# Row gathers with an index bound, and fillers whose index lies past it

## The chip, the cores and the metric

The kernel runs on one core of one Trainium2 chip. The metric is the device time of one execution in microseconds. Before the change it is 12,563.64 us, the median of 3 runs (12,558.11 to 12,564.33).

## What is computed

The reference is a session recommender over a graph. Two layers of graph convolution run over a table of 37,501 nodes with 128 features, with 450,000 weighted edges; then 1024 sessions of 50 items attend over the result, and each session is scored against all nodes.

```python
h = emb; acc = emb
for _ in range(2):
    h = segment_sum(vals[:, None] * h[cols], rows, num_segments=n)   # 450,000 edges
    acc = acc + h
g = acc / 3
hidden = g[items]
seq_hidden = take_along_axis(hidden, alias_inputs[:, :, None], axis=1)
sess = seq_hidden.sum(axis=1)
q = sess @ Wq.T + bq; k = seq_hidden @ Wk.T + bk; v = seq_hidden @ Wv.T + bv
w = softmax(einsum('bd,bld->bl', q, k) / sqrt(128))
select = 12 * normalize(einsum('bl,bld->bd', w, v))
scores = select @ normalize(g).T                                     # 1024 x 37501
```

Here `cols` is an edge's source and `rows` its destination. The kernel's gathers fetch `h[cols]`.

## The kernel before

**Bins, sets and tiles.** The nodes are cut into 147 bins of 256 (`BINS`, `BIN_NODES`). The result table of a layer stays in SBUF (`table`, 128 x 294 blocks x 128 features). The edges come as 128 partitions x 3516 columns and are handled in two sets of 1870 and 1646 columns (`SET_COLS`). Each set is sorted on the chip by a key of 32 bits that is read as a float: the bin's code in the upper byte, the node's place in its bin ("near") in the next byte, the source node in the lower 16 bits. Each set is sorted in 2048 columns (`SORT_COLS`), so there are places left over, and these carry fillers. A filler's weight is 0, so its row adds nothing.

**Two kinds of fillers.** `fill_bins` puts up to 127 fillers into each bin of each set, so that each bin has a multiple of 128 edges and a tile never has two bins. Their key is `bin_key_i`, built at lines 967 to 971, with the partition number (0 to 127) as the source. `make_keys` fills the columns past the edges with `LAST_KEY` plus a number from `filler_i`, an iota at line 516 that spreads them over distinct source rows; they sort behind all bins. What is left of both after the sort are `SET_TILES` = 2016 and 1792 tiles of 128 places, 3808 in all.

**Splitting and saving.** `sort` ends with `split_keys`: line 1165 takes the lower 16 bits as `src_plane`, line 1168 the near numbers. `split_places` makes the place of each tile's bin in the table (three instructions on one partition, lines 1151, 1155 and 1159). ACT saves the planes to HBM in `save_records`, heads first (the first 64 tiles), where line 837 waits for `src_split`. SP starts to load edges for the layer when the heads of set 0 are saved.

**The loop of a layer.** 119 bodies of 32 tiles, in 8 groups of 4 (`q`, `t`). SP loads sources, near numbers, weights and places of 8 tiles at a time (lines 457 and 459). POOL does one indirect DMA for each tile (line 535): 128 rows of 512 bytes by the 128 indices of one column of `edges`, into one of four groups of row buffers. Before a group POOL waits for the edges and for the matmuls that last read that buffer (`products`). DVE makes for each tile a 128x256 matrix `places` that has each edge's weight in its node's column (line 1209). PE multiplies it with the rows (line 636, two matmuls a tile), and DVE adds the product to the bin's 256 nodes in `table` (line 1234, "fold"). The first layer gathers from `emb`, the second from `h1_table` in HBM, which SP writes between the layers.

**What else runs beside it.** The sort of set 0 comes first (to 1085 us). The sort of set 1 runs on DVE between the folds of the first 63 bodies of layer one, with PE for the transposes and ACT for copies. After the two layers the table is normalized, sessions are gathered (line 558) and scored.

The gathers as they stand:

```python
for t in range(QUARTER):
    at = q % 2 * QUARTER + t
    pool.indirect_dma_start(
        rows[:, q % 4 * QUARTER + t, :], None, source,
        bass.IndirectOffsetOnAxis(edges[q // 2][:, at:at + 1], 0),
    ).then_inc(gathered[y][q % 4], 16)
```

Of the kernel before, what the change touches and what calls it, by code (L numbers as in the profile page):

```python
# [7 lines left out]
I32 = mybir.dt.int32  # L8
ALU = mybir.AluOpType
# [34 lines left out]
BIN_SHIFT = 24  # L44
LAST_KEY = float(2 ** 23)


# [128 lines left out]
def bass_graph_session_scores(  # L176
# [13 lines left out]
    with ctx:  # L190
# [86 lines left out]
        same_col = patterns[:, 768:896]  # L277
        FILLERS = SORT_COLS - min(SET_COLS)
        filler_i = in_room(12288 + 896, FILLERS, I32)

# [231 lines left out]
        def _(pool):  # L512
            pool.iota(row_i, [[1, BIN_NODES]], base=0, channel_multiplier=0).then_inc(patterns_made, 1)
            pool.iota(part_i[:, :], [[0, 1]], base=0, channel_multiplier=1).then_inc(patterns_made, 1)
            pool.iota(col8_i, [[0, LOWS], [1, COUNT_COLS]], base=0, channel_multiplier=0).then_inc(patterns_made, 1)
            pool.iota(filler_i, [[1, FILLERS]], base=0, channel_multiplier=N_NODES // P - 4).then_inc(patterns_made, 1)


            def gather_rows(y, source):
                @each_turn(pool, BODIES)  # L520
                def _(i):
                    edges_so_far = held(pool, (i + 1) * 32)
                    uses_so_far = [held(pool, i * 2 + k) for k in range(2)]
                    for q in range(BODY_GROUPS):

                        if y:
                            pool.wait_ge(h1_written, 16)
                        else:
                            pool.wait_ge(heads_saved[0], HEADS)
                        pool.wait_ge(edges_in[y][q // 2], edges_so_far)  # L530

                        wait_past(pool, products[y][q % 4], uses_so_far[q // 4])
                        for t in range(QUARTER):
                            at = q % 2 * QUARTER + t
                            pool.indirect_dma_start(  # L535
                                rows[:, q % 4 * QUARTER + t, :], None, source,
                                bass.IndirectOffsetOnAxis(edges[q // 2][:, at:at + 1], 0),
                            ).then_inc(gathered[y][q % 4], 16)

# [227 lines left out]
        def _(act):  # L767
# [62 lines left out]
            def save_records(z):  # L830
# [5 lines left out]

                act.wait_ge(src_split[z], 1)
                save(0, src_plane[z], head).then_inc(heads_saved[z], 16)
# [109 lines left out]
        def _(dve):  # L948
# [9 lines left out]
            done(dve.memset(ones_f[:, :], 1.0))  # L958
            dve.wait_ge(patterns_made, 4)
            done(dve.tensor_copy(row_f, row_i))  # L960
# [9 lines left out]
            done(dve.tensor_scalar(bin_key_i, bin_key_i, BIN_SHIFT, None, ALU.logical_shift_left))  # L970
            done(dve.tensor_tensor(bin_key_i, bin_key_i, part_i[:, 0:1].to_broadcast([P, BINS]), ALU.bitwise_or))
            done(dve.tensor_scalar(part_x[:, 0:1], part_i[:, :], COUNT_COLS - 1, None, ALU.bitwise_and))
# [49 lines left out]
            def make_keys(z):  # L1022
# [7 lines left out]
                                       ALU.bitwise_or))  # L1030
                done(dve.tensor_scalar(keys[z][0][:, SET_COLS[z]:SORT_COLS], filler_i[:, 0:SORT_COLS - SET_COLS[z]],
                                       LAST_KEY, None, ALU.add))

# [129 lines left out]
            def split_keys(z):  # L1163
                sorted_keys = sorted_of(keys[z][last_keys].bitcast(I32), z)
                dve.tensor_scalar(by_block(src_plane[z]), sorted_keys, 65535, None, ALU.bitwise_and
                                  ).then_inc(src_split[z], 1)
                yield
                dve.tensor_scalar(by_block(near_int[z]), sorted_keys, 16, BIN_NODES - 1,
                                  ALU.logical_shift_right, ALU.bitwise_and).then_inc(near_split[z], 1)
                yield  # L1170
# [299 lines left out]
```

## Time and profile before

| | |
|---|---|
| time, median of 3 runs | 12,563.64 us |
| time of the profiled execution | 12,571.92 us |
| its span | 12,569.7 us |
| POOL busy | 8311.1 us (66%) |
| DVE busy | 7841.2 us (62%) |
| PE busy | 6715.5 us (53%) |
| ACT busy | 1096.3 us (9%) |

The span is the time from the first to the last instruction of the profile, and 2.2 us of the execution lie outside it. Busy time is what an engine's own instructions took; register instructions, waits and branches are not in it. For POOL a gather's busy time is the time in which POOL writes the descriptors, not the time in which the rows travel. "Idle before" is the engine's idle time ahead of an instruction, put down to what ended it; "issue" means that the profile shows nothing that it waited for. An engine that is busy for a large share need not be the one that sets the end, and an engine that waits for nothing but itself, all along a stretch, does.

### The profile page before, as it was taken

The page shows a single profiled execution, that of the slowest core. Times are in us where ns is not written, and L with a number is a line of the kernel's source. Part 1 is how long each engine was busy: PE and PEld are TensorE (multiplying, and loading weights), DVE is VectorE, ACT ScalarE, POOL GpSimd, SP SyncE. Part 2 cuts the span into 40 slices and gives each one's busy share as a digit, 9 for nine tenths or more (in the row PEclk, how much of TensorE's full clock was granted, in tenths as well). Part 3 has the DMA queues.
Part 4 walks back from the last instruction along what each step waited for, and adds up shares of the span by engine and source line. Part 5 has one row for each costly group of instructions (what it writes and reads, how often), then busy time and mean ns, then how long its engine had stood idle before and what let it go on. Part 6 is the DMA issues. An engine that isn't in the chain of part 4 may idle for free.

```text
span 12569.7 us, 127238 instructions
## 1 busy us (share of the span) xinstructions
PE 6715.5 (53%) x33706; PEld 5866.3 (47%) x33706; DVE 7841.2 (62%) x18015; ACT 1096.3 (9%) x1011; POOL 8311.1 (66%) x8024
## 2 busy tenths in 40 slices
PE   3012555555555555555555555555555555554677
PEld 3012444544545555555544555555555555553233
DVE  9998777777777655555555555555555555556343
ACT  2432111111111000000000000000000000002223
POOL 0003888888888777777766777777777777775332
PEclk9855666676666777777777777777777777777788
DMA  0001111111111222222233222222222222225877
GB/s 18 0 0 30 42 41 41 43 44 43 43 43 43 58 53 54 53 54 54 53 83 79 59 59 58 58 58 59 58 58 58 59 58 57 54 54 101 164 181 205
DMA packets 801630, 763.16 MB, mean 61 GB/s; under 512 B 520739, under 2 KB 634020, under 8 KB 801190
## 3 DMA queue, kind: packets, MB, share of 16 engines
q0 software_dynamic: 256512, 525.85, 18.9%
q1 hardware_dynamic: 543202, 229.23, 6.4%
q10 hardware_dynamic: 1732, 5.87, 0.1%
q8 instruction: 86, 1.41, 0.0%
q14 instruction: 98, 0.80, 0.0%
HBM read 562.34 MB, written 198.00 MB: 60 GB/s over the span
## 4 chain that ended last, share of the span: by engine, by line
POOL 42%; issue 20%; PE 15%; DMA 14%; DVE 8%; SPq 1%; ACT 0%; POOLq 0%; DVEq 0%; ACTq 0%
POOL room L535 41%; PE banks L636 12%; DMA room<-h_table,edges 5%; DMA room<-in_emb,edges 5%; DMA out_scores<-room 4%; PE banks L715 2%; DVE table L1111 1%; DVE table L1108 1%; DVE table L1142 1%; DVE table L1145 1%; DVE table L1130 1%; SPq L457 1%; DVE room L1381 0%; DVE room L1383 0%; PE banks L578 0%
## 5 line engine op out<-in xcount | busy, mean ns | idle before, releaser
L636 PE MATMUL banks<-room 128*128 128x128 f32 x30464 | 5745.9, 366 | 4595.4 <-DMA room<-in_emb,edges 2509.0
L636 PEld LDWEIGHTS banks<-room 128*128 128x128 f32 x30464 | 5298.9, 270 | 5041.4 <-DMA room<-in_emb,edges 2466.4
L535 POOL DMA_INDIRECT room<-in_emb,edges x3808 | 4288.8, 1126 | 2263.8 <-DMA tile_place<-tile_places 1103.6
L1234 DVE TENSOR_TENSOR table<-table,banks 128x256 f32 x7616 | 3152.0, 414 | 4007.5 <-PE banks L636 3982.7
L535 POOL DMA_INDIRECT room<-h_table,edges x3808 | 3620.0, 951 | 1234.7 <-issue 1044.3
L1209 DVE TENSOR_SCALAR room<-row_f,edges 128x256 f32<-128x256 f32 x7616 | 3153.6, 414 | 3.3 <-DMA tile_place<-tile_places 3.2
L558 POOL DMA_INDIRECT room<-g_table,room x400 | 401.0, 1003 | 611.8 <-PE banks L697 417.4
L715 PE MATMUL banks<-table,room 128*128 (+1 forms) x1184 | 630.8, 687 | 280.0 <-ACT room L916 230.8
L715 PEld LDWEIGHTS banks<-table,room 128*128 128x128 f32 x1184 | 247.8, 219 | 622.4 <-issue 585.4
L782 ACT COPY room<-room 128x2048 f32<-128x2048 f32 x151 | 286.7, 1898 | 2430.1 <-DVE room L1145 2026.1
L599 PE MATMUL banks<-ident,table 128*128 128x128 f32 x208 | 48.0, 419 | 779.2 <-DVE table L1114 772.2
L879 ACT ACTIVATE room<-table 128x896 f32 (+1 forms) x42 | 39.8, 949 | 4790.0 <-DVE table L1234 4781.5
L599 PEld LDWEIGHTS banks<-ident,table 128*128 128x128 f32 x208 | 40.6, 222 | 785.4 <-issue 454.9
L1411 DVE COPY room<-banks 128x1024 f32<-128x1024 f32 x48 | 58.8, 1225 | 493.7 <-DMA out_scores<-room 388.4
L782 ACT COPY table<-table 128x2048 f32<-128x2048 f32 x151 | 286.7, 1899 | 651.7 <-DVE table L1145 482.9
L916 ACT COPY room<-banks 128x1024 f32<-128x1024 f32 (+1 forms) x248 | 246.4, 1002 | 655.1 <-DMA out_scores<-room 456.2
L864 ACT COPY room<-room 128x50 int32<-128x50 int32 (+1 forms) x10 | 2.1, 219 | 2419.8 <-DVE room L1295 2419.8
L1108 DVE TENSOR_TENSOR table<-table 128x1024 int32<-128x1024 f32 (+2 forms) x204 | 204.1, 1011 | 8.8 <-ACT table L797 5.7
L1111 DVE TENSOR_TENSOR table<-table 128x1024 f32<-128x1024 f32 (+2 forms) x204 | 204.6, 1014 | 0.0
L1114 DVE TENSOR_TENSOR table<-table 128x1024 f32<-128x1024 f32 (+2 forms) x204 | 204.5, 1013 | 0.0
L1111 DVE TENSOR_TENSOR room<-room 128x1024 f32<-128x1024 f32 (+1 forms) x185 | 201.9, 1100 | 0.0
L1108 DVE TENSOR_TENSOR room<-room 128x1024 int32<-128x1024 f32 (+1 forms) x185 | 201.6, 1099 | 0.0
(182 smaller groups left out, 2568.0 us busy)
## 6 DMA issues: line engine op xcount, KB each, us to landing
out_scores<-room SPq DMA_DIRECT2D x288, 512.0 KB, 2.7
room<-in_emb,edges POOLq DMA_INDIRECT x3808
room<-h_table,edges POOLq DMA_INDIRECT x3808
h_table<-table SPq DMA_DIRECT2D x1, 18816.0 KB, 67.9
room<-in_emb SPq DMA_DIRECT2D x98, 192.0 KB, 2.6
g_table<-table SPq DMA_DIRECT2D x1, 18816.0 KB, 67.8
edges<-sorted_edges SPq DMA_DIRECT2D x952, 12.0 KB
tile_place<-tile_places SPq DMA_DIRECT2D x952, 0.0 KB
```

The source lines that it names most:

```text
L457: sp.dma_start(edges[h][:, :].rearrange("p (w t) -> p w t", w=PLANES), sorted_v[:, :, tiles]).then_inc(edges_in[y][h], 16)
L535: pool.indirect_dma_start(rows[:, q % 4 * QUARTER + t, :], None, source, bass.IndirectOffsetOnAxis(edges[q // 2][:, at:at + 1], 0),).then_ ...
L558: pool.indirect_dma_start(seq_part(parity, x)[:, l, :], None, g_table, bass.IndirectOffsetOnAxis(group_items[parity][:, x * PART + l:x * P ...
L636: last = pe.matmul(product_ps(q, t)[:, h * DIM:(h + 1) * DIM], places[:, (q % 2) * QUARTER + t, h * P:(h + 1) * P], rows[:, q % 4 * QUARTE ...
L715: last = pe.matmul(banks[:, 2 * k + h, 0:w], select_t[parity], table[:, bass.ds(col + 512 * h, w)], start=True, stop=True)
L782: act.copy(vals[z][(s + 1) % 2], vals[z][s % 2]).then_inc(vals_copied[z], 1)
L916: act.copy(out_stage[k][:, 0:width], pair(k)[:, 0:width]).then_inc(taken[k], 1)
L1108: dve.tensor_tensor(above, a, b, ALU.is_lt if w else ALU.is_gt).then_inc(sort_step[z], 1)
L1111: dve.tensor_tensor(d if w else c, a, b, ALU.min).then_inc(sort_step[z], 1)
L1114: highest = dve.tensor_tensor(c if w else d, a, b, ALU.max)
L1209: return dve.tensor_scalar(places[:, (q % 2) * QUARTER + t, :], row_f, e[:, HALF_TILES + at:HALF_TILES + at + 1], e[:, 2 * HALF_TILES + at ...
L1234: dve.tensor_tensor(into, into, product_ps(q, t), ALU.add).then_inc(folds[y] if t < QUARTER - 1 else folded[y][q % 4], 1)
```

## The change

The gathers of both layers get a bound, `N_NODES - 1`: an index past it is skipped without an error, and nothing is copied for its row. The fillers now carry `NO_ROW` = 65535 as their source, in `bin_key_i` and behind `LAST_KEY`, so that they lie past the bound. `split_keys` gets one more instruction, which brings partition 0 of `src_plane` down to at most `N_NODES - 1`, so that each tile has one row that is gathered; it waits for the instruction before it, and ACT now waits for both. The iota of `filler_i` is gone, and with it one count of `patterns_made`. The session gathers of line 558 stay as they are.

```diff
@@ -43,6 +43,7 @@
 LOW_BINS = 74
 BIN_SHIFT = 24
 LAST_KEY = float(2 ** 23)
+NO_ROW = 2 ** 16 - 1
 
 
 QUARTER = 4
@@ -275,8 +276,6 @@
                                       patterns[:, 480:480 + BINS].bitcast(I32))
         col8_i = patterns[:, 640:768].bitcast(I32)
         same_col = patterns[:, 768:896]
-        FILLERS = SORT_COLS - min(SET_COLS)
-        filler_i = in_room(12288 + 896, FILLERS, I32)
 
         prod = patterns[:, :].rearrange("p (l d) -> p l d", d=DIM)
         picked_i = room[:, 12288 + PART * DIM:12288 + PART * DIM + S + 2 * LENGTH].bitcast(I32)
@@ -513,7 +512,6 @@
             pool.iota(row_i, [[1, BIN_NODES]], base=0, channel_multiplier=0).then_inc(patterns_made, 1)
             pool.iota(part_i[:, :], [[0, 1]], base=0, channel_multiplier=1).then_inc(patterns_made, 1)
             pool.iota(col8_i, [[0, LOWS], [1, COUNT_COLS]], base=0, channel_multiplier=0).then_inc(patterns_made, 1)
-            pool.iota(filler_i, [[1, FILLERS]], base=0, channel_multiplier=N_NODES // P - 4).then_inc(patterns_made, 1)
 
 
             def gather_rows(y, source):
@@ -535,6 +533,7 @@
                             pool.indirect_dma_start(
                                 rows[:, q % 4 * QUARTER + t, :], None, source,
                                 bass.IndirectOffsetOnAxis(edges[q // 2][:, at:at + 1], 0),
+                                bounds_check=N_NODES - 1, oob_is_err=False,
                             ).then_inc(gathered[y][q % 4], 16)
 
 
@@ -834,7 +833,7 @@
                 def save(w, x, tiles):
                     return act.dma_start(sorted_v[:, w, at + tiles.start:at + tiles.stop], x[:, tiles].bitcast(I32))
 
-                act.wait_ge(src_split[z], 1)
+                act.wait_ge(src_split[z], 2)
                 save(0, src_plane[z], head).then_inc(heads_saved[z], 16)
                 act.wait_ge(near_split[z], 1)
                 act.copy(near_plane[z], near_int[z]).then_inc(near_turned[z], 1)
@@ -956,7 +955,7 @@
             dve.memset(zeros_b, 0.0).then_inc(constants_made, 1)
             done(dve.memset(no_f[:, :], 0.0))
             done(dve.memset(ones_f[:, :], 1.0))
-            dve.wait_ge(patterns_made, 4)
+            dve.wait_ge(patterns_made, 3)
             done(dve.tensor_copy(row_f, row_i))
             done(dve.tensor_copy(part_f[:, :], part_i[:, :]))
             done(dve.tensor_scalar(ident[:, :], row_f[:, 0:P], part_f[:, 0:1], None, ALU.is_equal))
@@ -968,7 +967,7 @@
             done(dve.scalar_tensor_tensor(out=bin_key_i, in0=row_i[:, 0:BINS], scalar=1.0, in1=bin_step_i,
                                           op0=ALU.add, op1=ALU.add))
             done(dve.tensor_scalar(bin_key_i, bin_key_i, BIN_SHIFT, None, ALU.logical_shift_left))
-            done(dve.tensor_tensor(bin_key_i, bin_key_i, part_i[:, 0:1].to_broadcast([P, BINS]), ALU.bitwise_or))
+            done(dve.tensor_scalar(bin_key_i, bin_key_i, NO_ROW, None, ALU.bitwise_or))
             done(dve.tensor_scalar(part_x[:, 0:1], part_i[:, :], COUNT_COLS - 1, None, ALU.bitwise_and))
             done(dve.tensor_scalar(part_x[:, 1:2], part_i[:, :], 3, None, ALU.logical_shift_right))
             done(dve.tensor_copy(part_xf[:, :], part_x[:, :]))
@@ -1028,8 +1027,7 @@
                 done(dve.tensor_scalar(key_high[:, cols], key_high[:, cols], 16, None, ALU.logical_shift_left))
                 done(dve.tensor_tensor(keys[z][0][:, 0:SET_COLS[z]].bitcast(I32), key_high[:, cols], src[:, cols],
                                        ALU.bitwise_or))
-                done(dve.tensor_scalar(keys[z][0][:, SET_COLS[z]:SORT_COLS], filler_i[:, 0:SORT_COLS - SET_COLS[z]],
-                                       LAST_KEY, None, ALU.add))
+                done(dve.memset(keys[z][0][:, SET_COLS[z]:SORT_COLS], LAST_KEY + NO_ROW))
 
             HC = HIGHS * COUNT_COLS
 
@@ -1162,7 +1160,10 @@
 
             def split_keys(z):
                 sorted_keys = sorted_of(keys[z][last_keys].bitcast(I32), z)
-                dve.tensor_scalar(by_block(src_plane[z]), sorted_keys, 65535, None, ALU.bitwise_and
+                dve.tensor_scalar(by_block(src_plane[z]), sorted_keys, NO_ROW, None, ALU.bitwise_and
+                                  ).then_inc(src_split[z], 1)
+                dve.wait_ge(src_split[z], 1)
+                dve.tensor_scalar(src_plane[z][0:1], src_plane[z][0:1], float(N_NODES - 1), None, ALU.min
                                   ).then_inc(src_split[z], 1)
                 yield
                 dve.tensor_scalar(by_block(near_int[z]), sorted_keys, 16, BIN_NODES - 1,
```

## Rows read from the trace of the kernel before

**Rows 1.** Page, part 1: engine, busy us, share of span, instructions.

```profile
span 12569.7 us, 127238 instructions
...
PE 6715.5 (53%) x33706; PEld 5866.3 (47%) x33706; DVE 7841.2 (62%) x18015; ACT 1096.3 (9%) x1011; POOL 8311.1 (66%) x8024
```

**Rows 2.** Page, part 4: the chain that ended last, by engine and by line.

```profile
POOL 42%; issue 20%; PE 15%; DMA 14%; DVE 8%; SPq 1%; ACT 0%; POOLq 0%; DVEq 0%; ACTq 0%
...
by line: POOL room L535 41.2%; issue 20.5%; PE banks L636 11.8%; DMA room<-h_table,edges 5.0%; DMA room<-in_emb,edges 4.7%; DMA out_scores<-room 3.7%; PE banks L715 1.9%; DVE table L1111 1.4%; DVE table L1108 1.4%; DVE table L1142 1.3%; DVE
```

**Rows 3.** Groups of POOL: line, op, count, busy us, mean ns, idle before it.

```profile
L535 POOL DMA_INDIRECT room<-in_emb,edges x3808 | 4288.8, 1126 | 2263.8 <-DMA tile_place<-tile_places 1103.6 <-issue 1062.6 <-PE banks L636 97.5
L535 POOL DMA_INDIRECT room<-h_table,edges x3808 | 3620.0, 951 | 1234.7 <-issue 1044.3 <-PE banks L636 115.8 <-DMA tile_place<-tile_places 74.6
...
L516 POOL IOTA room<- 128x402 int32 x1 | 0.5, 453 | 0.0
...
L514 POOL IOTA part_i<- 128x1 int32 x1 | 0.1, 123 | 0.0
```

**Rows 4.** Timeline from 7000 us: start, duration, engine, line, idle before.

```profile
7002.16 0.94 POOL L535 DMA_INDIRECT room<-h_table,edges  x1 [0.30 <-issue]
...
7003.40 0.95 POOL L535 DMA_INDIRECT room<-h_table,edges  x1 [0.30 <-issue]
...
7015.89 0.94 POOL L535 DMA_INDIRECT room<-h_table,edges  x1 [0.30 <-PE banks L636]
```

**Rows 5.** Line 535 alone, 7000 to 11400 us: ns min/median/max, idle until.

```profile
L535 POOL DMA_INDIRECT room<-h_table,edges x3506: 940/944/1315, 6999.7 to 11399.5; - x195
...
  issue: 961.1, 3154
  PE banks L636: 107.3, 352
```

**Rows 6.** Line 535 alone, whole span: durations, first and last start.

```profile
L535 POOL DMA_INDIRECT room<-in_emb,edges x3808: 940/944/3337, 1105.6 to 6553.6; - x191
L535 POOL DMA_INDIRECT room<-h_table,edges x3808: 940/944/1315, 6629.1 to 11408.2; - x191
```

**Rows 7.** Line 535 alone, 4300 to 6550 us.

```profile
L535 POOL DMA_INDIRECT room<-in_emb,edges x1797: 940/944/1076, 4300.0 to 6549.8; - x200
```

**Rows 8.** Line 1165 alone, the split of the sorted keys: durations, starts.

```profile
L1165 DVE TENSOR_SCALAR room<-room x1: 1675/1675/1675, 4204.8 to 4204.8; 128x1792 int32<-128x1792 int32 x1
```

**Rows 9.** Busy time of each engine in two windows, clock, DMA share.

```profile
core 0: us, PE busy (x) PEld busy (x) DVE busy (x) ACT busy (x) POOL busy (x), PEclk, DMA share, GB/s
...
2000.00:3000.00 1000.00, 535.66 (x2722) 494.68 (x2723) 741.18 (x1540) 115.96 (x107) 807.10 (x634) 0.67 0.18 43
...
7000.00:8000.00 1000.00, 580.46 (x3190) 535.02 (x3188) 559.21 (x1620) 0.00 (x0) 757.06 (x798) 0.77 0.24 59
```

**Rows 10.** Waits: who for whom, us in total, times, longest us.

```profile
POOL room L535 <- issue: 2106.9, 6914, 0.3
...
POOL room L535 <- DMA tile_place<-tile_places: 1178.2, 2, 1103.6
...
POOL room L535 <- PE banks L636: 213.3, 700, 0.3
```

**Rows 11.** Timeline from 1084 to 1106 us, around the first gather.

```profile
1084.93 2.20 DVE L1165 TENSOR_SCALAR room<-table 128x2016 int32<-128x2016 int32 x1
...
1089.19 2.30 DVE L1151 TENSOR_SCALAR room<-table 1x2016 int32<-1x2016 int32 x1
...
1091.53 1.20 DVE L1155 TENSOR_SCALAR table<-room 1x2016 int32<-1x2016 int32 x1
...
1105.57 1.25 POOL L535 DMA_INDIRECT room<-in_emb,edges  x1 [1103.63 <-DMA tile_place<-tile_places]
```

**Rows 12.** Line 558 alone, the session gathers.

```profile
L558 POOL DMA_INDIRECT room<-g_table,room x400: 938/944/2269, 11484.1 to 12421.1; - x134
```

## The prediction, made before the changed kernel was run

> **What bounds the kernel now.** I read the page's totals first. POOL has the largest busy share, 66%, but no engine is near its full span, so the share alone does not say what bounds the kernel [rows 1]. The chain that ended last says more: 41.2% of it is POOL at line 535, the gathers of the two layers, another 20.5% is "issue", and the matmuls of line 636 carry only 11.8% [rows 2]. So the reader should next look at POOL alone. It does 3808 gathers from the embedding table and 3808 from the h1 table, and between two of them it waits for hardly anything: the idle time is "issue" [rows 3].
>
> The order of time shows what "issue" is. In the second layer a gather runs 0.94 us, then POOL is idle 0.30 us, then the next one runs, and this goes on whatever PE and DVE do [rows 4]. In the stretch from 7000 us on, 3506 gathers have a shortest time of 940 ns and a median of 944 ns, and the gaps sum to 961.1 us over 3154 and 107.3 us over 352, which is 0.305 us each in both groups [rows 5]. A gap put down to PE is thus no longer than one put down to nothing: PE had freed the buffer before. A pace of 0.944 + 0.305 = 1.249 us gives 3808 x 1.249 = 4756 us; the second layer's gathers start at 6629.1 and the last starts at 11408.2 [rows 6], 4779 us. POOL's own pace is the whole of that layer.
>
> In the first layer there are two parts. From 4300 us on, after the second set of edges is sorted, 1797 gathers again have a median of 944 ns [rows 7]. Up to 4205 us, where the keys of the second set are split [rows 8], DVE sorts between its folds, and there gathers are stretched: between 2000 and 3000 us, 634 gathers are busy 807.1 us, 1.27 us each [rows 9]. With 0.305 us of gap for each this makes 807 + 193 = 1000 us, the whole window, so POOL is the bound there too; what stretches a gather is what DVE does at the time. The total for both layers is 4288.8 + 3620.0 = 7908.8 us of gather [rows 3] and 7616 x 0.305 = 2323 us of gap, 10,232 us of 12,570.
>
> So the question is only what the change does to the time of one gather. 1 ns on each of 7616 gathers is 7.6 us. A difference under 0.2%, 25 us, which is about what a measurement of this kernel can tell from no change, is 3.3 ns a gather: a third of a per cent of its 944.
>
> **How much is skipped.** The kernel has 3808 tiles of 128 rows, 487,424 places, for 128 x 3516 = 450,048 edges. The rest, 37,376 places or 7.7%, are fillers. They are of two kinds: those that fill up the last tile of each bin in each set, and whole tiles at the end of each set. Counted over the reference's edges there are 77 + 59 = 136 tiles of fillers alone, and 8832 + 11,136 = 19,968 fillers in tiles that also hold edges (19,968 + 136 x 128 = 37,376). Partition 0 of a filler tile is still gathered, so about 37,376 - 136 = 37,240 rows are skipped in each layer, 74,480 in all.
>
> **What a skipped row is worth.** A gather of 128 rows takes 944 ns, 7.4 ns a row if all of it is for rows and 0 if all is fixed. No row of the trace shows a gather of fewer rows, so the two ends stay. At 7.4 ns the change saves 74,480 x 7.375 = 549 us, at 0 it saves nothing. The 128x1 iota, a POOL instruction that has one word for each of 128 partitions, takes 123 ns [rows 3]; POOL work that is not per row is thus there but small against 944, while the descriptors of 16 queues need some closing work of their own. I take the middle, 275 us, 3.7 ns a row. A gain could not be lost to the next engine: in the window from 7000 to 8000 us PE is busy 580 us and DVE 559 us for 798 gathers [rows 9], 0.73 and 0.70 us a tile against POOL's 1.25. In the stretch with the sort DVE is busy 741.2 us for 634 tiles, 1.17 us against 1.58.
>
> **What the rows that land are worth.** Nothing. 7.6% fewer bytes leave the DMA engines lighter, but they are busy 0.24 in that window [rows 9], and POOL does not wait for a landing. PE does, since its rows are issued so late; with four groups of row buffers its wait follows POOL's pace.
>
> **What the bound costs.** This is the term that no row of before shows. There are two places. The first is the sequencer: a bound held in a register may need a register instruction for each gather. Where POOL has its waits for a new group, four gathers apart, and where it turns its loop, the gap is the same 0.30 us: of 7616 gaps all but the two at the start of a layer are put down to nothing or to PE, 6914 and 700, and the longest of each kind is 0.3 us [rows 10]. So instructions of the sequencer lie beside the gather that runs, and one more costs 0. If that cover were gone it would be some tens of ns, but the gather's 944 ns would have to be used up first. The second is the work on the 128 indices. It could cost 0, where the comparison is made anyway or beside the writing of descriptors. For the other end the nearest row is again the iota of 128 words at 123 ns [rows 3]: one more pass over the indices. 7616 x 0.123 = 937 us. I take 0, for this reason only: a gather has to read, multiply and add each index already, and a comparison of values at hand adds least to that. But the choice is thin. Break-even is 549 / (7616 x 128) = 0.56 ns a row at the best saving, 0.28 ns at the middle one.
>
> The present gather spends 7.4 ns on a row in all (944 / 128) [rows 5], so nothing in it can now be a costly branch on each row. The Trainium skill, in "GPSIMD Engine Reference", section 3.1, states that data-dependent branching costs about 12 cycles an element, at the 1.2 GHz of section 1: that is 10 ns a row, an estimate of 1.28 us a gather, and by it the kernel would come out near 22,300 us. No row here shows such a branch; it speaks against the change and is part of the slower rival below.
>
> **The small parts.** The minimum on partition 0 is a new DVE instruction between the two that split the keys, and it has a wait of its own. Behind it on DVE stand the split of the near numbers and the three instructions for the places; ACT waits for it before it saves the sources; SP and POOL wait for all of these saves. The same kind of instruction on 1x2016 takes 1.20 and 2.30 us in the two forms there are, and the first gather comes at 1105.57 us, right behind this chain [rows 11], so it is on the path for set 0: I take +2 us. For set 1 it falls at 4205 us [rows 8], while gathers go on and POOL has no wait longer than 0.3 us until the layer ends [rows 10]: 0, covered by DVE's spare 0.41 us a tile. The iota of the fillers goes (0.45 us [rows 3], at the start, off any wait but DVE's first), a copy from it becomes a memset of the same 178 or 402 columns, and the or with a column becomes an or with a constant; I take all of these at 0, in a chain of DVE work that ends only at 1085 us [rows 11]. The sort has the same instructions whatever the keys hold. Matmuls, folds and weights keep their number and shape. The gathers of the session stage, line 558, keep their form [rows 12].
>
> The sum against the profiled execution of 12,571.9 us (span 12,569.7): -275 + 0 + 0 + 2 = -273, 12,299 us. That execution lies 8 us above the median of 12,563.64, so for the median it is 12,290 us, 2.2% less.
>
> **The rivals.**
> - A, the forecast: the comparison is free and a skipped row's descriptors are not written. 12,564 + 2 - 549 = 12,017 to 12,566 less a few, 12,290 in the middle. For it: a gather's time is POOL's own and the work is per row to some part. Against: nothing in the trace shows a gather that is shorter than 938 ns [rows 12].
> - B, nothing shorter: the skipped row still gets its place in the queue, made harmless, and the comparison is free. Then the rows are saved where they were free already, on the DMA engines, and the time is 12,566 us. For it: gathers have the same median of 944 ns in every stretch without a sort [rows 5, 7, 12], which fits code that has one fixed form. This is also the case in which the change doesn't do what it says for the time.
> - C, slower: the comparison is work for each index on POOL, in line with the writing of descriptors. It decides from 0.28 ns a row on. At the iota's 123 ns a gather and with the middle saving kept, 12,564 + 2 + 937 - 275 = 13,228 us. If skipping saves nothing it is 13,500 us. For it: POOL's work on a gather has no slack, every ns shows 7616 times, and only 7.6% of the rows pay it back. Against: the price is taken from an instruction of another kind.
>
> **How the numbers follow.** A 0.46, B 0.15, C 0.39, of which 0.12 lie above 13,230 us. The likeliest is A, at 12,290 us, with a range of its own of 12,015 to 12,540. The range for 8 in 10 goes from the full saving, 12,015, to C's price, 13,230. The chance of faster by over 0.2% is A's, 0.45; within 0.2% is B and the thin ends of A and C, 0.16; slower is the rest, 0.39.
>
> **What would show it.** The group of line 535 with its minimum, median and maximum is the one to read. Under A the full tiles keep 944 ns and the whole filler tiles, at the end of each set, are much shorter, some 500 ns; under B all stay at 944; under C the median rises, and the filler tiles show what a skipped row costs beside it. The gap should stay at 0.305 us; if it grows, the sequencer was not hidden. Line 558 should keep 944 ns. If POOL then waits for PE by more than 0.3 us, or the first gather starts much later than 1108 us, a term is missing. The prediction is wrong if one checked row costs more than 0.3 ns.

## The result, and the profile after

The changed kernel takes 12,896.1 us (median of 4 runs, 12,890.43 to 12,905.4) against 12,560.88 us before (median of 4). The ratio is 1.0269, with a 95% interval of 1.0251 to 1.0286: 2.7% slower. The forecast was 12,290 us, 2.2% faster.

The page of the changed kernel, its totals, the software queue of the gathers and the groups of POOL:

```profile
span 12888.5 us, 134855 instructions
...
PE 6826.6 (53%) x33706; PEld 5980.5 (46%) x33706; DVE 7859.3 (61%) x18017; ACT 1097.5 (9%) x1011; POOL 8635.3 (67%) x8023
...
q0 software_dynamic: 256512, 488.17, 17.5%
...
L533 POOL DMA_INDIRECT room<-in_emb,edges x3808 | 4421.2, 1161 | 2266.1 <-issue 2171.4
...
L533 POOL DMA_INDIRECT room<-h_table,edges x3808 | 3811.8, 1001 | 1236.1 <-issue 1057.7
...
L557 POOL DMA_INDIRECT room<-g_table,room x400 | 401.4, 1003 | 602.3 <-PE banks L696 409.2
```

The gathers of both layers (now line 533) are dearer: a mean of 1161 and 1001 ns where [rows 3] has 1126 and 951. The session gathers, which got no bound, still have a mean of 1003 ns, so it is not POOL as a whole that slowed. The same queue in the page of before:

```profile
q0 software_dynamic: 256512, 525.85, 18.9%
```

The bytes of the queue went down from 525.85 to 488.17 MB, so rows are skipped indeed. The number of packets, 256,512, is exactly that of before.

Line 533 alone in the second layer, to be read beside [rows 5] (duration in ns as shortest/median/longest, first and last start; below it what ended POOL's idle time):

```profile
L533 POOLq MOVE  x3372: 29/29/29, 7000.2 to 11398.3; - x199
L533 POOL DMA_INDIRECT room<-h_table,edges x3371: 992/997/1387, 6999.2 to 11399.8; - x199
...
  issue: 934.5, 3067
  PE banks L635: 92.6, 304
```

The median went from 944 to 997 ns and the shortest from 940 to 992. The gaps are 934.5 / 3067 = 0.305 us as before. New on POOL's sequencer is a register move of 29 ns for each gather. Now the same line over the whole span, for the starts of the two layers [rows 6], and then in a stretch in the second layer where the tiles hold fillers alone, so that 127 of the 128 rows of every gather are skipped:

```profile
L533 POOL DMA_INDIRECT room<-in_emb,edges x3808: 992/997/3346, 1107.5 to 6687.9; - x191
L533 POOL DMA_INDIRECT room<-h_table,edges x3808: 992/997/1387, 6764.9 to 11735.8; - x191
```

```profile
L533 POOL DMA_INDIRECT room<-h_table,edges x76: 992/997/1057, 9299.9 to 9397.6; - x76
```

From first to last start, layer one grew from 5448.0 to 5580.4 us, and layer two from 4779.1 to 4970.9 us: +132 and +192, together +324 us. The span grew by 318.8 us. (The medians of the two kernels lie 335 us apart; these are two single executions.) So all of the loss lies in the gathers. And a gather that skips 127 rows has the same median of 997 ns as one that skips none.

Busy times of the engines in the two windows of [rows 9]:

```profile
core 0: us, PE busy (x) PEld busy (x) DVE busy (x) ACT busy (x) POOL busy (x), PEclk, DMA share, GB/s
2000.00:3000.00 1000.00, 537.73 (x2687) 498.33 (x2688) 731.13 (x1515) 112.66 (x105) 810.72 (x622) 0.65 0.17 41
7000.00:8000.00 1000.00, 565.98 (x3058) 522.46 (x3057) 539.14 (x1560) 0.00 (x0) 766.57 (x767) 0.76 0.23 54
```

In the second layer POOL does 767 gathers in place of 798 in 1000 us: 1.304 us each against 1.253, +51 ns. In the window with the sort it does 622 in place of 634: 1.608 against 1.577 us, +30 ns. Beside DVE's sort, where gathers are stretched anyway, they grew by less than in the second layer, which has no sort; no run shows why.

The new minimum, in the timeline of the changed kernel (start, duration, engine, line, operation), beside [rows 11]:

```profile
1085.49 2.22 DVE L1163 TENSOR_SCALAR room<-table 128x2016 int32<-128x2016 int32 x1
1087.75 1.20 DVE L1166 TENSOR_SCALAR room<-room 1x2016 int32<-1x2016 int32 x1
...
1107.47 1.21 POOL L533 DMA_INDIRECT room<-in_emb,edges  x1 [1105.95 <-issue]
```

It takes 1.20 us and the first gather starts at 1107.47 us, 1.9 us later than before.

### The profile page after: what moved, and what is told of

The parts are those of the page before. It is cut to its first block, busy times and chain, and to the rows that moved or that the text cites. A ratio compares the mean times of both kernels' runs of the same rounds, so it can differ in the third digit from the quotient of the medians.

```text
span 12888.5 us, 134855 instructions
## 1 busy us (share of the span) xinstructions
PE 6826.6 (53%) x33706; PEld 5980.5 (46%) x33706; DVE 7859.3 (61%) x18017; ACT 1097.5 (9%) x1011; POOL 8635.3 (67%) x8023
## 3 DMA queue, kind: packets, MB, share of 16 engines
q0 software_dynamic: 256512, 488.17, 17.5%
## 4 chain that ended last, share of the span: by engine, by line
issue 30%; POOL 30%; PE 17%; DMA 14%; DVE 8%; POOLq 1%; SPq 1%; ACT 0%; DVEq 0%; ACTq 0%
POOL room L533 29%; PE banks L635 14%; DMA room<-in_emb,edges 5%; DMA room<-h_table,edges 5%; DMA out_scores<-room 4%; PE banks L714 2%; DVE table L1109 1%; DVE table L1106 1%; DVE table L1140 1%; DVE table L1143 1%; POOLq L533 1%; DVE table L1128 1%; SPq L456 1%; DVE room L1382 0%; DVE room L1384 0%
## 5 line engine op out<-in xcount | busy, mean ns | idle before, releaser
L635 PE MATMUL banks<-room 128*128 128x128 f32 x30464 | 5860.0, 371 | 4805.3 <-DMA room<-in_emb,edges 2589.0
L635 PEld LDWEIGHTS banks<-room 128*128 128x128 f32 x30464 | 5412.3, 275 | 5252.2 <-DMA room<-in_emb,edges 2526.2
L533 POOL DMA_INDIRECT room<-in_emb,edges x3808 | 4421.2, 1161 | 2266.1 <-issue 2171.4
L533 POOL DMA_INDIRECT room<-h_table,edges x3808 | 3811.8, 1001 | 1236.1 <-issue 1057.7
L557 POOL DMA_INDIRECT room<-g_table,room x400 | 401.4, 1003 | 602.3 <-PE banks L696 409.2
L1109 DVE TENSOR_TENSOR room<-room 128x1024 f32<-128x1024 f32 (+1 forms) x185 | 201.6, 1099 | 0.0
L1112 DVE TENSOR_TENSOR room<-room 128x1024 f32<-128x1024 f32 (+1 forms) x185 | 201.5, 1098 | 0.0
```

Of the source, the lines that this page charges most:

```text
L533: pool.indirect_dma_start(rows[:, q % 4 * QUARTER + t, :], None, source, bass.IndirectOffsetOnAxis(edges[q // 2][:, at:at + 1], 0), bounds ...
L557: pool.indirect_dma_start(seq_part(parity, x)[:, l, :], None, g_table, bass.IndirectOffsetOnAxis(group_items[parity][:, x * PART + l:x * P ...
L635: last = pe.matmul(product_ps(q, t)[:, h * DIM:(h + 1) * DIM], places[:, (q % 2) * QUARTER + t, h * P:(h + 1) * P], rows[:, q % 4 * QUARTE ...
L1109: dve.tensor_tensor(d if w else c, a, b, ALU.min).then_inc(sort_step[z], 1)
L1112: highest = dve.tensor_tensor(c if w else d, a, b, ALU.max)
```

## The experiments

Each run is compared with runs of the kernel before on its own chip, so the times of before differ a little.

The theory after the result, theory 1: the bound costs some 52 ns on each gather whatever the indices are, and a skipped row costs POOL as much as one that is read. The rivals: the check costs more, and skipping gives part of it back; the cost is not the check's but the skipping's, or the register move's, or comes from the small parts.

### The bound alone, and the rest alone

The bound without any skipping: the kernel before, fillers and all, with this edit.

```diff
                                 bass.IndirectOffsetOnAxis(edges[q // 2][:, at:at + 1], 0),
+                                bounds_check=N_NODES - 1, oob_is_err=False,
                             ).then_inc(gathered[y][q % 4], 16)
```

> The kernel before with the bound on the gathers and nothing else: every filler still has a row of the table, so nothing is skipped. Theory 1 (the bound costs a fixed 52 ns on each gather, whatever the indices are, and a skipped row saves nothing): the gathers go from 944 to 997 ns at the median, the time is that of the changed kernel less the 2 us of the new minimum, about 12,890 us. Rival 2 (the check costs more than 52 ns and skipping gives some of it back): the gathers take more than 997 ns and the time is above 12,900 us. Rival 3 (it is the skipping that costs, not the check): 944 ns, 12,561 us.

Measured: 12,901.7 us against 12,552.7 us before, a ratio of 1.0275 (1.0258 to 1.0292). Its line 535 and its queue:

```profile
L535 POOL DMA_INDIRECT room<-h_table,edges x3808: 992/997/1385, 6789.5 to 11769.5; - x191
```

```profile
q0 software_dynamic: 256512, 525.85, 17.1%
```

The bound alone makes the whole loss, at 997 ns a gather (rival 2 asked for more), while 525.85 MB show that no row is skipped. The intervals of this run and of the changed kernel overlap: skipping 74,164 rows (below) changed nothing that can be measured.

The other half: the minimum and its wait in the kernel before.

```diff
                 dve.tensor_scalar(by_block(src_plane[z]), sorted_keys, 65535, None, ALU.bitwise_and
                                   ).then_inc(src_split[z], 1)
+                dve.wait_ge(src_split[z], 1)
+                dve.tensor_scalar(src_plane[z][0:1], src_plane[z][0:1], float(N_NODES - 1), None, ALU.min
+                                  ).then_inc(src_split[z], 1)
...
-                act.wait_ge(src_split[z], 1)
+                act.wait_ge(src_split[z], 2)
```

> The kernel before with the new minimum on partition 0 and its wait, and nothing else. Theory: the first gather starts 1 to 2 us later, gathers stay at 944 ns, the time is 12,555 + 2 us and can't be told from before. Rival (the small parts carry a loss of their own): above 12,580 us.

Measured: 12,586.3 against 12,582.3 us, a ratio of 1.0001 (0.9992 to 1.0011), the same. The 12,580 us set for the rival was meant for a chip on which the kernel before takes 12,553 us, and does not apply to this one. The first gather starts at 1107.3 us and gathers stay at 944 ns:

```profile
L535 POOL DMA_INDIRECT room<-in_emb,edges x3808: 940/944/3339, 1107.3 to 6547.2; - x191
```

### The register move

```diff
+            bound = pool.to_reg(N_NODES - 1)
+
             def gather_rows(y, source):
...
-                                bounds_check=N_NODES - 1, oob_is_err=False,
+                                bounds_check=bound, oob_is_err=False,
```

> The changed kernel with the bound in one register that is loaded once before the loops, in place of a register move before each gather. Theory 1 (the moves lie beside the gather that runs): same time as the changed kernel, 12,896 us within 10, gap 0.305 us, gathers 997 ns. Rival (the register move, or the wait for it, is what costs 52 ns): gathers near 944 ns and about 12,565 us.

Measured: 12,890.8 us, a ratio of 1.0265 (1.0248 to 1.0283), the same as the changed kernel. The 7616 moves are gone from the trace and the gathers are what they were:

```profile
L535 POOL DMA_INDIRECT room<-h_table,edges x3808: 992/997/1387, 6780.4 to 11760.7; - x191
...
  issue: 2132.9, 7000
```

So the move lay beside the running gather at no cost, and what costs 53 ns is the bound in the gather itself.

### What a skipped row is worth

The changed kernel with the bound in the middle of the table; about half of the edges' rows are left out.

```diff
-                                bounds_check=N_NODES - 1, oob_is_err=False,
+                                bounds_check=N_NODES // 2 - 1, oob_is_err=False,
```

> The changed kernel with the bound at 18,749, the middle of the table, for both layers: about half of the edges' rows are left out too, and the tiles of fillers alone have all 128 rows skipped. Theory 1 (a skipped row still gets a descriptor, of 4 bytes, at the same price): gathers at 997 ns as in the changed kernel, time 12,896 us within 15. Rival 2 (a skipped row saves something, hidden so far by a dearer check): 54% of the rows skipped in place of 7.6% would take seven times the saving, so gathers clearly under 997 ns, and the time under 12,850 us.

Measured: 12,904.0 us, a ratio of 1.0277 (1.026 to 1.0294).

```profile
L533 POOL DMA_INDIRECT room<-h_table,edges x3808: 992/997/1382, 6777.2 to 11758.4; - x191
```

```profile
q0 software_dynamic: 256512, 258.72, 10.6%
```

The queue moved 258.72 MB, half of before, and the gathers take the same 997 ns. The sizes of the packets in the traces say what a skipped row becomes. Before, each gather is 16 packets of 4096 bytes (8 rows of 512) and 16 of 4 bytes. In the changed kernel the number is the same, and the data packets come in the sizes 4096, 3588, 3080 and so on down to 32, in steps of 508 bytes. So each skipped row still moves 4 bytes, which I read as a descriptor of 4 bytes in its place. The missing bytes divided by 508 give 74,164 skipped rows in the changed kernel (37,082 a layer) and 525,838 here. Seven times the skipping bought nothing.

Then the cost of a row that is not in the instruction at all, with and without the bound. These four kernels gather the first 64 or 16 rows of each tile and leave the others out.

```diff
-                                rows[:, q % 4 * QUARTER + t, :], None, source,
-                                bass.IndirectOffsetOnAxis(edges[q // 2][:, at:at + 1], 0),
+                                rows[0:64, q % 4 * QUARTER + t, :], None, source,
+                                bass.IndirectOffsetOnAxis(edges[q // 2][0:64, at:at + 1], 0),
```

> The kernel before with each gather cut to the first 64 of its 128 rows (the other 64 rows of the buffer are not filled, so half of the edges are left out). It measures what a row that is not there saves. If all of the 944 ns is for rows: 472 ns at the median. If all is fixed: 944 ns. My guess is in between, about 600 ns. The time then goes down with 7616 gathers as long as POOL is the bound, to about 10,500 us if PE and DVE follow.

> The same 64 rows, with the bound (nothing lies past it). Theory 1a (the bound is a fixed cost of an instruction): 52 ns above the run with 64 rows and no bound. Theory 1b (the bound is a cost of each index, 0.41 ns): 26 ns above it.

> The kernel before with each gather cut to its first 16 rows (seven eighths of the edges left out). With the 64 rows it shows whether the time is a line in the rows: if so, its value is (128-row time) - 7/4 of the step from 128 to 64. PE and DVE will be the bound then, so the time of a gather is to be read, and not the span.

> The same 16 rows, with the bound. Theory 1a (fixed per instruction): 52 ns above the run with 16 rows and no bound. Theory 1b (per index): 6 to 7 ns above it.

Line 535's gathers from the h1 table, in four fences: 64 rows without and with the bound, 16 rows without and with it.

```profile
L535 POOL DMA_INDIRECT room<-h_table,edges x3808: 900/907/1297, 6532.9 to 11180.2; - x191
```

```profile
L535 POOL DMA_INDIRECT room<-h_table,edges x3808: 938/942/1477, 6623.9 to 11408.6; - x191
```

```profile
L535 POOL DMA_INDIRECT room<-h_table,edges x3808: 842/847/1440, 6406.3 to 10892.1; - x191
```

```profile
L535 POOL DMA_INDIRECT room<-h_table,edges x3808: 886/890/1274, 6489.5 to 11096.7; - x191
```

| rows in a gather | no bound, median ns | with bound | difference |
|---|---|---|---|
| 128 | 944 | 997 | 53 |
| 64 | 907 | 942 | 35 |
| 16 | 847 | 890 | 43 |

My guess of 600 ns for 64 rows was far off, and so was 10,500 us for that kernel's time (12,359.4 us, one run): nearly all of a gather is fixed. From 16 to 128 rows the median grows by 97 ns, 0.87 ns a row. It is not a straight line, for which 16 rows should have taken 944 - 7/4 x 37 = 879 ns and not 847: the step is 1.25 ns a row up to 64 rows and 0.58 ns a row beyond.

By the medians the bound's cost is neither the 52 / 26 / 7 of a cost of each index nor a constant 52: it is 35 to 53 ns, in no order of the rows. But the time is made of all gathers, and the short ones spread more. So here are the group lines of the second layer, whose second number behind the bar is the mean: 128 rows with the bound (the run of the bound alone, beside 951 ns in [rows 3]), then 64 rows without and with it, then 16 rows without and with it.

```profile
L535 POOL DMA_INDIRECT room<-h_table,edges x3808 | 3821.1, 1003 | 1236.4 <-issue 1067.6
L535 POOL DMA_INDIRECT room<-h_table,edges x3808 | 3488.0, 916 | 1235.4 <-issue 1038.6
L535 POOL DMA_INDIRECT room<-h_table,edges x3808 | 3624.8, 952 | 1237.3 <-issue 1060.1
L535 POOL DMA_INDIRECT room<-h_table,edges x3808 | 3326.3, 873 | 1236.2 <-issue 1057.3
L535 POOL DMA_INDIRECT room<-h_table,edges x3808 | 3448.2, 906 | 1235.9 <-issue 1081.6
```

The means grow by 52, 36 and 33 ns. They fall with the rows, and 33 of the 52 ns are still there at an eighth of the rows, so most of the cost is fixed. The spans follow the means and not the medians: 12,357.2 to 12,582.9 us with 64 rows and 12,068.6 to 12,268.7 us with 16 (one run each), 226 and 200 us for the bound, against 353 us in the run of the bound alone. POOL was still the bound at 16 rows, against what I had expected.

### Fillers that all read one row

One can also ask for fillers with one legal index, and no bound. The first try changed the constant, and with it the mask of the source bits in the split, so that the edges' sources fell on 256 rows and the kernel gathers other rows than the edges name:

```diff
-NO_ROW = 2 ** 16 - 1
+NO_ROW = N_NODES - 1
...
-                                bounds_check=N_NODES - 1, oob_is_err=False,
```

> The changed kernel without the bound, and with node 37500 as the source of all fillers in place of the number past the table: the new minimum, the memset, the or with a constant and the missing iota stay. Theory 1: 944 ns a gather and 12,561 + 2 = 12,563 us. A rival in which the small parts or the order of the fillers carry some of the loss: more than 12,575 us. If many reads of one row of the table were slow to land: line 535's gathers stay at 944 ns but PE waits longer for them, most in the tiles of fillers alone.

Measured: 12,665.9 us, a ratio of 1.0084 (1.0067 to 1.0101), where the theory had 12,563. In the window from 4210 to 4310 us, in the tiles of fillers alone, POOL falls behind (63 gathers in 100 us; before has 81, below):

```profile
core 0: us, PE busy (x) PEld busy (x) DVE busy (x) ACT busy (x) POOL busy (x), PEclk, DMA share, GB/s
4210.00:4310.00 100.00, 48.45 (x212) 44.85 (x211) 38.30 (x112) 0.00 (x0) 59.26 (x63) 0.64 0.91 55
```

The second try keeps the mask:

```diff
-                dve.tensor_scalar(by_block(src_plane[z]), sorted_keys, NO_ROW, None, ALU.bitwise_and
+                dve.tensor_scalar(by_block(src_plane[z]), sorted_keys, 65535, None, ALU.bitwise_and
```

> The changed kernel without the bound, all fillers with node 37500 as their source, and the mask of the source bits at 65535, so that every edge's row is gathered (in the run of all but the bound the mask had changed too, and the edges' sources fell on 256 rows). Theory 3 (128 reads of one row in one gather land slowly, and that is what lost 100 us there): gathers at 944 ns, but over 1.4 us from start to start in the tiles of fillers alone, and a time of 12,620 to 12,670 us. Rival (the 256 rows of the edges were slow): 12,557 us.

Measured: 12,717.9 against 12,582.3 us, a ratio of 1.0109 (1.0092 to 1.0126), above the 12,620 to 12,670 us that I had expected. The gathers themselves keep their median of 944 ns:

```profile
L533 POOL DMA_INDIRECT room<-in_emb,edges x3808: 938/944/3338, 1106.9 to 6597.1; - x191
```

The window, first in this kernel and then in the kernel before:

```profile
4210.00:4310.00 100.00, 48.01 (x214) 44.39 (x215) 35.27 (x104) 0.00 (x0) 58.72 (x62) 0.65 0.92 63
7000.00:8000.00 1000.00, 582.16 (x3184) 536.47 (x3183) 555.19 (x1615) 0.00 (x0) 757.64 (x796) 0.76 0.25 58
```

```profile
4210.00:4310.00 100.00, 59.67 (x320) 55.40 (x320) 54.74 (x160) 4.31 (x2) 75.62 (x81) 0.75 0.29 81
```

With one row as the source of all fillers POOL does 62 gathers in 100 us in place of 81 (1.61 us from start to start), and the DMA engines are busy 0.92 in place of 0.29, while they move fewer bytes. What grew is POOL's waiting: besides the start of each layer it waits 16 times for the loads of the edges, 60 us in all, where the kernel before never does. Outside the filler tiles (7000 to 8000 us) all is as before. In the trace a packet of 4096 bytes, eight reads of that one row, takes 1540 ns on average in this window, where one of eight different rows takes 240 in the second layer of before. So theory 3, that many reads of one row land slowly, holds in its mechanism, and the spread of the fillers over distinct rows in the kernel before is worth 1%. For the first try this means that the 256 rows of the edges were not what was slow.

### Leaving gathers out

```diff
+EMPTY = (SET_BODIES[0] - 2, SET_BODIES[0] - 1, BODIES - 1)
...
-                @each_turn(pool, BODIES)
-                def _(i):
+                def body(i, left_out):
...
-            def multiply(y, i, q):
-                pe.wait_ge(gathered[y][q % 4], i * (32 * QUARTER) + (q // 4 + 1) * (16 * QUARTER))
+            def multiply(y, i, q, left_out=0):
+                if left_out is not None:
+                    pe.wait_ge(gathered[y][q % 4], (i - left_out) * (32 * QUARTER) + (q // 4 + 1) * (16 * QUARTER))
```

> The kernel before without the gathers of three bodies that hold fillers alone (bodies 61, 62 and 118 of 119, 96 tiles, in each layer); PE does not wait for them, and multiplies what lies in the buffers by weights of 0. It is what a skip that cost POOL nothing would bring for these tiles. If POOL's pace is all that counts: 192 x 1.249 = 240 us less, 12,315 us. If PE and DVE, which still do these tiles at 0.73 and 0.70 us of busy time, hold POOL up at the buffers: about 192 x 0.4 = 80 us less, 12,475 us. I expect the second.

Measured: 12,470.3 against 12,582.3 us, a ratio of 0.9911 (0.9894 to 0.9927): 112 us less for 192 gathers, which is between the two cases and nearer to the second. In the window in which two of the bodies fall:

```profile
4210.00:4310.00 100.00, 68.76 (x458) 63.12 (x457) 75.06 (x224) 1.84 (x1) 47.10 (x50) 0.84 0.23 62
```

This window mixes tiles with and without a gather. The stretch inside it in which POOL does nothing, and how it ends there and in the second layer:

```profile
4228.00:4266.00 38.00, 29.16 (x228) 26.31 (x227) 37.65 (x116) 0.00 (x0) 0.00 (x0) 1.00 0.05 5
...
4266.20 0.94 POOL L546 DMA_INDIRECT room<-in_emb,edges  x1 [38.27 <-PE banks L650]
...
9064.52 0.95 POOL L546 DMA_INDIRECT room<-h_table,edges  x1 [44.02 <-PE banks L650]
```

DVE is busy 37.65 of these 38 us and does 116 instructions, two a tile: without gathers a tile takes 0.66 us, and DVE is what bounds it there. POOL has left out 64 gathers, 80 us, and then waits 38 and 44 us for its buffers. From fold to fold the tiles without gathers take 0.66 and 0.70 us in the two pairs of bodies and 0.64 and 0.65 in the last bodies of the layers, 0.67 on average. By that, 192 x (1.249 - 0.67) = 111 us, which is the measured gain. Then all engines with one body less in each set:

```diff
+SET_TILES = (SET_TILES[0] - BODY_TILES, SET_COLS[1] + PAD_TILES - BODY_TILES)
...
-                at = SET_AT[z] + z * PAD_TILES
+                at = z * SET_TILES[0]
```

> The kernel before with one body of 32 tiles less in each set (1984 and 1760 tiles in place of 2016 and 1792), on all engines; for the reference's edges these tiles hold fillers alone, so all is computed. Theory (a filler costs its share of an instruction, and only leaving the instruction out saves it): 128 gathers fewer at 1.249 us, 160 us less, 12,395 us. Rival (the tail tiles lie under other work): less than 80 us.

Measured: 12,422.3 against 12,582.3 us, a ratio of 0.9874 (0.9857 to 0.989): 160 us less, as the sum of 128 x 1.249 us has it. Line 535 in it:

```profile
L535 POOL DMA_INDIRECT room<-in_emb,edges x3744: 940/944/3332, 1105.4 to 6466.6; - x198
L535 POOL DMA_INDIRECT room<-h_table,edges x3744: 940/944/1327, 6543.7 to 11242.0; - x198
```

This version is faster than both kernels, and it computes all for these edges, which need 1939 and 1733 tiles (counted over the reference's edges, as in the prediction) where 1984 and 1760 are left. The kernel before has room for any edges, this one has not. A count taken on the chip that ends the loops early would keep both; that was not tried.

## Why the prediction was wrong, step by step

- *What bounds the kernel* held. POOL's pace, a gather plus 0.305 us of gap, is the time of both layers in every kernel here: 7616 gathers that grew by some 50 ns in the second layer and less beside the sort gave +324 us between the two traces, and 128 gathers fewer on all engines gave -160 us.
- *What the bound costs* is the step that failed: "I take 0". Its first place, the sequencer, was right; the moves are hidden. Its second, the work in the gather itself, is 53 ns at 128 rows and +324 us in the two layers (335 us between the medians, and 12,901.7 - 12,552.7 = 349 us in the run of the bound alone). This term alone turns the forecast gain into a loss. The argument for 0, that a gather reads and multiplies each index already so that a comparison adds least, set a new piece of work on the one engine without slack at nothing, with no row behind it. The upper end, a pass of 123 ns, had the right side and was 2.3 times too dear.
- *What a skipped row is worth* failed as well: the middle, 275 us, in place of 0. The bounds of 0 and 549 us were right as bounds. The argument that POOL work that is not per row is "there but small against 944" was wrong: at 16 rows a gather still takes 847 of 944 ns. Even rows that are left out of the instruction would have been worth an estimated 0.87 ns each, 65 us for 74,164 of them. Skipped ones are worth nothing; that each still moves its 4 bytes fits this.
- *How much is skipped*: 37,240 a layer forecast, 37,082 in the packets' bytes. The other 158 are fillers on partition 0 of tiles that also hold edges.
- *The small parts*: +2 us forecast, 1.9 us measured at the first gather, and no difference in time.
- *What the rows that land are worth*: nothing, as forecast; 267 MB fewer in the run with half the rows skipped moved no time.
- *The rivals*: the result lies between B and C. It also lies inside the stated range of 12,015 to 13,230 us, but only because C's price of 937 us, which was 2.9 times too dear, had set its upper end. It has B's mechanism for the skipped row, which costs its full price, and C's sign and point of decision, a dearer gather on POOL. C's picture of work for each index is at most a part of it, since 33 of 52 ns remain with 16 rows. C's 13,228 us was made of 937 us where 324 were right, and of a saving of 275 where none was. With both at their measured values C's own sum gives 12,564 + 2 + 324 = 12,890 us, which is arithmetic on the measured terms and not a test of it. B and C were set up as if only one could be; the two terms were independent, and a rival with B's 0 for the saving and a fraction of the iota's pass was missing.
- *The weighing of the branch*: 53 ns over 128 indices is 0.41 ns a row at most. The Trainium skill, "GPSIMD Engine Reference", section 3.1, has about 12 cycles an element for data-dependent branching, an estimate of 10 ns a row and 1.28 us a gather at the 1.2 GHz of its section 1; by that rule the kernel would have come to some 22,300 us. The trace, with 53 ns a gather, does not agree with it for this instruction.
- *How little a row costs*: the Trainium skill, "DMA: Bandwidth & Descriptors", section "Anatomy of one DMA — SWDGE (gpsimd) path", says that many descriptors can be emitted before their incremental cost shows. The runs with 128, 64 and 16 rows agree in that this cost is small, 0.87 ns a row beside 847 ns for 16 rows, though it does show, with 60 ns more at 64 rows than at 16.

What stays open: what the bound's time is spent on inside the gather, why the median's step is smaller at 64 rows than at 16 while the mean's is not, and why gathers beside the sort pay 30 ns of it and not 51. Every run with a bound also had `oob_is_err=False`, so the two are not told apart. Whether the exception for partition 0 is needed with the bound at the table's end was not tried either. In the run with half the rows skipped, tiles without any row left did run (77 and 59 in each layer, whose partition 0 held node 37500, past that bound), and they ended like the others, at 997 ns.

## What to carry to other kernels

Where an engine runs at its own pace with no slack, a flag on its instruction is not free until a run says so, and the price is multiplied by the count, here up to 53 ns on each of 7616 gathers. Before counting on skipped work, ask what the bounded engine does for it: here skipping saved bytes on the DMA engines, which were idle three quarters of the time, and not one instruction of POOL. A whole instruction left out is what saves: 1.249 us each where all engines leave the tile out, and 0.58 us (112 / 192) where DVE and PE still do it.

## What the runs showed of the hardware

- A gather of 128 rows of 512 bytes is 944 ns of POOL, of 64 rows 907 and of 16 rows 847: the rows are 0.87 ns each on average (1.25 up to 64 rows, 0.58 beyond), the rest is fixed. I had expected half.
- A bound adds 53, 35 and 43 ns to these medians, and 52, 36 and 33 ns to the means; most of it is there whatever the rows. With 128 rows it shows no dependence on how many indices lie past it (none, 7.6% or 54%).
- A skipped row still moves 4 bytes and saves POOL nothing.
- Many reads of one row of HBM at a time are slow: a packet of eight takes 1540 ns on average in place of 240, and the DMA engines are busy 0.92 in place of 0.29.
